# Reordering the front of a routed expert and window attention kernel: router work of the next group ahead of dense work, the table beside the last sends, attention inputs between expert slots

## The chip, the cores and the metric

One core of a Trainium2 chip runs the kernel. The metric is the device time of one execution in microseconds (us). It is the median of three executions: 740.83 us (738.25 to 743.94).

## What is computed

A macaron block on 4096 tokens (16 sequences of 256) of 128 features, all in float32. A mixture-of-experts layer, a window attention layer and the same mixture-of-experts layer again are each added to the stream:

```python
x = x + 0.5 * _L0_ffn_ref(_layernorm(x), ...)
x = x + _L0_attn_ref(_layernorm(x), ...)
x = x + 0.5 * _L0_ffn_ref(_layernorm(x), ...)

# ffn: 8 experts, the best 2 of each token, hidden size 256
logits = jnp.dot(r_in, router_w)              # r_in: x under an RMS norm, scaled
probs = softmax(logits); _, top_k_idx = top_k(logits, 2)
gate0 = einsum('bld,ehd->bleh', x, gating_w[:, 0])
gate1 = einsum('bld,ehd->bleh', x, gating_w[:, 1])
out = einsum('bleh,ehd,ble->bld', gelu(gate0) * gate1, linear_w, combine)

# attention: 16 heads of 8, windows of 64 queries over 128 keys
attn = softmax(where(valid, scores, -1e9)); out = (attn @ v) @ Wo.T + bo
```

## The kernel before

**Tiles.** The tokens form 32 tiles of 128 rows, in 8 groups of `TG` = 4 tiles. Each engine has its own program, written out by hand, and the engines meet only at semaphores, so the order of the calls in each program is the order of the work.

**The front (first layer).** Seven groups are *sent*: each token's row is written twice to a region of device memory that belongs to its expert (`xs_rows`), by indirect DMAs that GpSimd issues, eight to a group (`route`, L399 to L413; a send is L406). Group 0 (`DENSE`) is *dense*: all eight experts are computed for it and added with weights, on data that is on the chip. `ORDER` is (1, 0, 2, ..., 7), with index k below.

For a sent group, TensorE transposes the four tiles (`transposes_of_router`, L509) into one PSUM bank, ScalarE copies them out (`router_rows`, L866), TensorE makes the logits (L517), VectorE scales them, finds the two largest and counts tokens (`first_route`: L1061, L1067, L1070, `one_hot` L1077 to L1087), TensorE sums the counts over partitions (`prefixes`, L526 and L527), and VectorE makes of them the row numbers to which GpSimd sends (`rows_in_regions`, L1094 to L1102). ScalarE also makes the second copy of the rows (`second_rows`, L870) and the normalised rows of the following group (`first_rows`).

The dense work lies between these: for each expert e the gates (`dense_gates`, L806, two halves of two 128x512 products each; a row counts each twice), the gelu on ScalarE (`dense_gate`, L984), the gated rows on VectorE (`dense_gated_rows`, L1394), the products (`dense_products`, L816) and the weighted sum into `X` on VectorE (`dense_sum`, L1402). TensorE's program of a group is:

```python
transposes_of_router(k, g, rows_bank)
logits(k, logits_bank, ...)
prefixes(SENT.index(g), prefixes_bank)     # not for the dense group
dense_step(k)    # products(k - 3), then gates(k - 1), both halves
```

**Between front and first pass.** `totals` (L533) sums the last counts, and `table` (L1127 to L1153) works out on VectorE which expert and which row belong to each of 64 slots. Ahead of it VectorE waits for all dense sums and takes the statistics of the dense tiles; GpSimd (`attention_scales`, L449), ScalarE (`attention_rows`, L927) and TensorE (`stage`, L693 to L705, run by `attend(-4)` to `attend(-2)`) make the attention inputs of the first sequence, and GpSimd masks its queries (`mask_queries`, L441). The SP queue first copies the middle values (`middle_values(0)`, L334 and L335), then writes eight tails of zeros at the ends of the regions (L303), waits for all sends, and loads slots of rows (L315).

**The expert passes.** `ffn(0)` runs 64 slots of 128 rows, `ffn(1)` 72. A slot is a transpose (L543) with its copy (L878), gates (L554), gelu (L883), product with the second half (`gate`, L1169), the down matmuls (L568), the copy out (`result`, L1185) and a scatter to `ys_rows` by GpSimd (L422). Slots are in a ring of `XRING` = 8 buffers; the first eight and the last eight are written out (on ScalarE four and four), the rest is a loop of eight (four). Attention for 32 tiles lies between the two passes. In the second pass the table already stands beside the last group's sends.

Of the kernel before, what the change touches and what calls it, by code (L numbers as in the profile page):

```python
# [54 lines left out]
FIRST = (0, PHASE_SLOTS[0])  # L55
SENDS = (16 * TG * TOPK * len(SENT), 16 * TG * TOPK * (len(SENT) + GROUPS))
# [44 lines left out]
def macaron(nc, x, wq, bq, wk, bk, wv, bv, wo, bo, rscale, rw, experts, pes, consts, picks, out):  # L101
# [8 lines left out]
    with ExitStack() as ctx:  # L110
# [83 lines left out]
        M0, M1 = PS[:, 6, :], PS[:, 7, :]  # L194

# [44 lines left out]
        totals_ready, totals_done, totals_read = sem("totals_ready"), sem("totals_done"), sem("totals_read")  # L240
# [37 lines left out]
        def _(sp):  # L278
# [86 lines left out]
        def _(pool):  # L365
# [49 lines left out]
            def results(ph):  # L415

                with pool.Fori(0, PHASE_SLOTS[ph] // XRING) as i:
                    for r in range(XRING):
                        pool.wait_ge(yo_ready, FIRST[ph] + i * XRING + r + 1)

                        pool.sem_inc(tiles_sent, 1)
                        pool.indirect_dma_start(ys, bass.IndirectOffsetOnAxis(ap=XS[:, r, D:D + 1].bitcast(U32), axis=0),  # L422
                                                YO[:, r, :], None).then_inc(ys_out[r], 16)
# [67 lines left out]
            attention_scales(DENSE)  # L491
            mask_queries(0)
# [9 lines left out]
        def _(pe):  # L502
# [18 lines left out]
            def prefixes(k, bank):  # L521
# [5 lines left out]
                pe.matmul(bank[:, 0:TG * E], ONES, BT[:, 0:TG, :].rearrange("p t e -> p (t e)"), start=False, stop=True)\  # L527
                    .then_inc(px_done, 1)

            def totals(ph, bank):  # L530

                pe.wait_ge(totals_ready, ph + 1)
                pe.matmul(bank[:, TG * E:(TG + 1) * E], ONES, BT[:, 0, :], start=True, stop=True).then_inc(totals_done, 1)  # L533

            def ffn(ph):
# [150 lines left out]
            def stage(i):  # L686
# [3 lines left out]
                if odd:  # L690
                    if seq(s):
                        for a in range(TS):
                            ins = pe.matmul(M0[:, a * P:(a + 1) * P], XAT[:, a * P:(a + 1) * P], WV[:, :],  # L693
                                            start=True, stop=True)
                    if seq(s + 1):
                        if (s + 1) * TS % TG == 0:
                            pe.wait_ge(xa_ready, (s + 1) * TS // TG + 1)
                        for a in range(TS):
                            ins = pe.transpose(M0[:, L + a * P:L + (a + 1) * P], XA[:, (s + 1) * TS % TG + a, :], IDN)
                    if seq(s) or seq(s + 1):  # L700
                        ins.then_inc(vx_done, 1)
                elif seq(s):
                    pe.wait_ge(xat_ready, s + 1)
                    pe.matmul(M0[:, 0:L], WQ[:, :], XAT[:, :], start=True, stop=True)  # L704
                    pe.matmul(M0[:, L:2 * L], WK[:, :], XAT[:, :], start=True, stop=True).then_inc(qk_done, 1)  # L705
# [22 lines left out]
            def router_part(i):  # L728
# [9 lines left out]
                if (g := group(i, -10)) is not None:  # L738
                    prefixes(len(SENT) + g, M1)
# [80 lines left out]
            def dense_step(k):  # L820


                if 0 <= k - 3 < E:
                    dense_products(k - 3)
# [25 lines left out]
            ffn(0)  # L850

# [5 lines left out]
            totals(1, M1)  # L857
# [4 lines left out]
        def _(act):  # L862
# [9 lines left out]
            def ffn(ph):  # L872
# [20 lines left out]
                for s in range(RING):  # L893
# [597 lines left out]
```

## Time and profile before

| | us |
|---|---|
| median of three executions | 740.83 (738.25 to 743.94) |
| the profiled execution | 740.63 |
| its span, first to last instruction | 738.8 |
| start of the gates of slot 0 in the first pass | 152.82 |

The profile records one execution. Its page gives busy time by engine; further views give stretches (busy time of each engine, the granted clock of TensorE as a share of full speed, the DMA share), a timeline (instructions in order, merged where they follow each other), and the chain of work that ended last. In a timeline the columns are start, duration (of the merged instructions together), engine, line, operation, output and input, their shapes and the count; in brackets stands the idle time of the engine before it and what ended that. PE is TensorE, DVE is VectorE, ACT is ScalarE, POOL is GpSimd, and SPq is the DMA queue that SyncE feeds.

### The profile page before, as it was taken

The numbers are of one execution on the slowest core, as the hardware profiler recorded it, in microseconds if no ns is written. First come the engines' busy times: TensorE is split into PE (matmuls) and PEld (weight loads), VectorE is DVE, ScalarE is ACT, GpSimd is POOL, SyncE is SP. The second block draws the span as 40 slices with busy tenths as digits, with TensorE's granted clock in tenths as the row PEclk, the third lists the DMA queues.
The fourth block names the chain that finished last, engine by engine and source line by source line (L and its number), as shares of the span: only waits on it lengthen the run. The fifth ranks groups of instructions, "written<-read, shape, count | busy, mean of one in ns | idle before, by whom it ended". The sixth has DMA issues, their size and how long they took to land.

```text
span 738.8 us, 20771 instructions
## 1 busy us (share of the span) xinstructions
PE 562.2 (76%) x7242; PEld 482.3 (65%) x7243; DVE 415.2 (56%) x1431; ACT 275.8 (37%) x627; POOL 363.0 (49%) x425
## 2 busy tenths in 40 slices
PE   1777686279999976999998989888752499998940
PEld 0444464168888965888877877776542488897830
DVE  6443444435655667668777667564234266665647
ACT  1312211123333323666746565463322133333314
POOL 8744664425555544134545565551507555555530
PEclk9977769579999975999999999998855599999975
DMA  9400110122222212211212111111001222222239
GB/s 278 146 26 32 40 45 32 39 59 73 78 75 78 71 60 72 53 25 47 56 50 59 31 32 39 34 33 34 30 1 50 66 75 80 76 73 76 78 93 277
DMA packets 60134, 49.34 MB, mean 67 GB/s; under 512 B 8736, under 2 KB 53536, under 8 KB 59936
## 3 DMA queue, kind: packets, MB, share of 16 engines
q1 hardware_dynamic: 51872, 31.51, 16.2%
q0 software_dynamic: 8192, 16.86, 6.9%
q8 instruction: 49, 0.80, 0.5%
q14 instruction: 21, 0.17, 0.1%
HBM read 23.55 MB, written 20.59 MB: 60 GB/s over the span
## 4 chain that ended last, share of the span: by engine, by line
PE 57%; issue 18%; DVE 12%; SPq 4%; DMA 3%; ACT 3%; another core or an unknown queue 2%; DVEq 1%; POOL 0%; POOLq 0%; ACTq 0%
PE PS L554 17%; PE PS L568 9%; PE PS L622 5%; PE PS L806 4%; PE PS L616 4%; PE PS L816 3%; PE PS L543 3%; DVE X L1232 3%; DVE MB L1260 3%; PE PS L770 2%; PE PS L612 2%; PE PS L517 1%; PE PS L704 1%; PE PS L768 1%
## 5 line engine op out<-in xcount | busy, mean ns | idle before, releaser
L422 POOL DMA_INDIRECT ys_rows<-YO,XS x136 | 130.9, 963 | 124.6 <-DVE YO L1185 66.6
L554 PE MATMUL PS<-XST,WG 128*128 128x128 f32 x1088 | 154.0, 286 | 6.3 <-DVE WG L1178 4.8
L406 POOL DMA_INDIRECT xs_rows<-XN,IDX x120 | 117.7, 980 | 62.3 <-issue 53.3
L554 PEld LDWEIGHTS PS<-XST,WG 128*128 128x128 f32 x1088 | 136.6, 197 | 14.0 <-ACT XST L878 6.9
L1169 DVE TENSOR_TENSOR AV<-PS,GA 128x256 f32<-128x256 f32 x136 | 57.7, 424 | 98.7 <-ACT GA L883 72.7
L1260 DVE TENSOR_REDUCE MB<-PS 128x8 f32<-128x1024 f32 x64 | 78.2, 1222 | 57.6 <-PE PS L612 43.5
L568 PE MATMUL PS<-EXP,AV 128*128 x544 | 85.3, 280 | 9.0 <-DVE AV L1169 7.9
L883 ACT ACTIVATE GA<-PS 128x256 f32<-128x256 f32 x136 | 52.3, 385 | 103.6 <-PE PS L554 66.0
L616 PE MATMUL PS<-QM,K 32*128 32x128 f32 x1024 | 81.4, 292 | 12.5 <-DVE MB L1260 10.8
L622 PE MATMUL PS<-MOP,PICKS 32*128 32x128 f32 x1024 | 79.9, 290 | 4.0 <-issue 3.7
L907 ACT ACTIVATE PT<-PS 128x1024 f32<-128x1024 f32 x64 | 64.4, 1023 | 46.4 <-remote 18.5
L616 PEld LDWEIGHTS PS<-QM,K 32*128 32x128 f32 x1024 | 67.4, 193 | 19.7 <-issue 19.6
L568 PEld LDWEIGHTS PS<-EXP,AV 128*128 128x128 f32 x544 | 72.5, 194 | 10.9 <-issue 10.8
L622 PEld LDWEIGHTS PS<-MOP,PICKS 32*128 32x128 f32 x1024 | 66.5, 192 | 12.8 <-issue 10.8
L1178 DVE COPY WG<-EXP 128x512 f32 x136 | 61.9, 456 | 12.9 <-issue 10.3
L878 ACT COPY XST<-PS 128x128 f32<-128x128 f32 x136 | 36.1, 266 | 85.4 <-PE PS L543 76.3
L612 PE MATMUL PS<-K,QM 32*128 32x128 f32 x768 | 61.6, 292 | 4.8 <-DVE MB L1260 4.4
L543 PE MATMUL PS<-CN,XS 128*128 128x128 f32 x136 | 40.6, 298 | 31.3 <-DMA XS<-xs_rows 29.0
L612 PEld LDWEIGHTS PS<-K,QM 32*128 32x128 f32 x768 | 52.1, 198 | 6.1 <-DVE MB L1260 4.7
L441 POOL TENSOR_TENSOR QM<-QS,CN 128x256 f32<-128x256 f32 x64 | 38.6, 635 | 29.7 <-ACT QS L922 29.6
L379 POOL TENSOR_TENSOR rstd_rt<-vareps_rt,NHALF 128x4 f32<-128x4 f32 x8 | 8.3, 1036 | 80.3 <-DVE vareps_rt L1041 80.3
L1185 DVE COPY YO<-PS 128x128 f32<-128x128 f32 x136 | 38.5, 283 | 10.7 <-PE PS L568 9.1
(172 smaller groups left out, 899.9 us busy)
## 6 DMA issues: line engine op xcount, KB each, us to landing
XS<-xs_rows SPq DMA_DIRECT2D x136, 64.5 KB
VM<-VM SPq DMA_DIRECT2D x32, 128.0 KB, 2.4
XN<-ys_rows SPq DMA_DIRECT2D x16, 256.0 KB, 5.2
YG<-ys_rows SPq DMA_DIRECT2D x14, 256.0 KB
EXP<-experts SPq DMA_DIRECT2D x1, 3072.0 KB, 11.2
ys_rows<-YO,XS POOLq DMA_INDIRECT x136
X<-x SPq DMA_DIRECT2D x4, 512.0 KB, 6.4
xs_rows<-XN,IDX POOLq DMA_INDIRECT x120
```

The costliest lines, as they stand in the source:

```text
L406: pool.indirect_dma_start(xs, bass.IndirectOffsetOnAxis(ap=IDX[:, place, c, i:i + 1], axis=0), XN[:, c, place, i, :], None).then_inc(scatt ...
L422: pool.indirect_dma_start(ys, bass.IndirectOffsetOnAxis(ap=XS[:, r, D:D + 1].bitcast(U32), axis=0), YO[:, r, :], None).then_inc(ys_out[r], 16)
L543: pe.transpose(XTP[r % 2], XS[:, r, 0:D], IDN).then_inc(xt_done, 1)
L554: ins = pe.matmul(HPS[r % 2][:, c * P:(c + 1) * P], WG[r % 2][:, c * P:(c + 1) * P], XST[r % 2][:, :], start=True, stop=True)
L568: ins = pe.matmul(YPS[r % 2], AV[r % 2][:, c * P:(c + 1) * P], EXP[:, bass.ds(o + (GW + c * D), D)], start=(c == 0), stop=(c == 1))
L612: return pe.matmul(ABANK[a % 2][:, v * P:(v + 1) * P], queries(t, a, v), window(t, a, v), start=True, stop=True)
L616: return pe.matmul(BBANK[a][:, v * P:(v + 1) * P], window(t, a, v), queries(t, a, v), start=(v == 0), stop=False, skip_group_check=True)
L622: return pe.matmul(BBANK[a][:, v * P:(v + 1) * P], SEL[strip(a), pick, :], MOP[t % 2][strip(a), 0, :], start=False, stop=True, skip_group_ ...
L907: return act.activation(PT[t % 2][:, 2 * half:2 * half + 2, :], PS[:, 2 + 2 * half:4 + 2 * half, :], ACT.Exp)
L1169: dve.tensor_tensor(AV[r % 2][:, :], HPS[r % 2][:, HID:GW], GA[r % 2][:, :], ALU.mult)\
L1178: dve.tensor_copy(WG[r % 2][:, :], EXP[:, bass.ds(o, GW)]).then_inc(wg_ready, 1)
L1260: return dve.tensor_reduce(out, PS[:, 0:2, :].rearrange("p a (v k) -> p a v k", k=P), AX_X, ALU.max, negate=True)
```

## The change

Six edits, all in the order of work in the front, except where said.

1. **TensorE.** The transposes and logits of groups k = 0 and 1 come first. In the loop the prefixes of k are followed by the transposes and logits of k + 1, and then by the dense step. The dense step makes the products of expert k - 2 instead of k - 3. ScalarE's program is turned round in the same way: the copies of k + 1, then the rows of k + 2, then the gelu.
2. **Totals** are a third matmul in the last group's prefixes, and one more addition in `one_hot` makes their input. `totals` and its semaphores are gone. This holds for the second pass too.
3. **VectorE** makes the dense sum one group earlier (k - 3), gated rows after the row numbers, and `table(0)` ahead of the last dense sums and gated rows. The sum of expert 7 stands within `ffn(0)`, behind the first two column copies.
4. **The dense tiles' attention inputs** move into the first slots of `ffn(0)`: statistics after slots 0 and 1, moments after 2 (VectorE), scales after the scatter of slot 3 (GpSimd), rows at slots 7 and 8 (ScalarE), the three stages at slots 10, 12 and 14 (TensorE) and 11, 13 and 15 (ScalarE), in PSUM bank 4, and the masking of queries after the scatter of slot 14 (GpSimd).
5. **Written-out slots**: in the first pass 16 instead of 8 (ScalarE 16 instead of 4), in the second 8 on all engines.
6. **SP**: `middle_values(0)` moves from ahead of `ffn(0)` to behind the first loads of results.

```diff
-            middle_values(0)
             ffn(0)
             for g in (1, 2):
                 for c in range(TOPK):
                     load_results(g, c)
+            middle_values(0)
...
+                for s in range(WRITTEN[ph] * XRING):
+                    result(s // XRING, s % XRING)
+                    if ph == 0 and s == 3:
+                        attention_scales(DENSE)
+                    if ph == 0 and s == 14:
+                        mask_queries(0)
+                with pool.Fori(WRITTEN[ph], PHASE_SLOTS[ph] // XRING) as i:
...
-            attention_scales(DENSE)
-            mask_queries(0)
             exponentials(0)
...
+                if last:
+                    ins = pe.matmul(bank[:, TG * E:(TG + 1) * E], ONES, BT[:, TG, :], start=True, stop=True)
+                ins.then_inc(px_done, 1)
...
-                for r in range(XRING):
-                    step(0, r)
-                with pe.Fori(1, n // XRING - 1) as i:
+                for s in range(WRITTEN[ph] * XRING):
+                    if ph == 0 and s == 0:
+                        pe.wait_ge(dense_added, TG * E)
+                    step(s // XRING, s % XRING)
+                    if ph == 0 and s in (10, 12, 14):
+                        i = s // 2 - 9
+                        stage_bank_free(i)
+                        stage(i, EARLY)
+                with pe.Fori(WRITTEN[ph], n // XRING - 1) as i:
...
-                if 0 <= k - 3 < E:
-                    dense_products(k - 3)
+                if 0 <= k - 2 < E:
+                    dense_products(k - 2)
...
+            def router_rows(k):
+
+                transposes_of_router(k, ORDER[k], rows_bank)
+                logits(k, logits_bank, XD if ORDER[k] == DENSE else XNT)
+
+            router_rows(0)
+            router_rows(1)
             for k, g in enumerate(ORDER):
-                transposes_of_router(k, g, rows_bank)
-                logits(k, logits_bank, XD if g == DENSE else XNT)
                 if g != DENSE:
-                    prefixes(SENT.index(g), prefixes_bank)
+                    prefixes(SENT.index(g), prefixes_bank, k == GROUPS - 1)
+                if 1 < k + 1 < GROUPS and k > 0:
+                    router_rows(k + 1)
...
                 dense_step(k)
-            for k in range(GROUPS, E + 3):
+            for k in range(GROUPS, E + 2):
                 dense_step(k)
-                if k == GROUPS:
-                    totals(0, prefixes_bank)
             pe.wait_ge(px_used, len(SENT))
-            pe.wait_ge(totals_read, 1)
-
-            for i in range(-4, -1):
-                attend(i)
-            pe.wait_ge(dense_added, TG * E)
+            ffn(0)
             pe.wait_ge(v_ready, 1)
             pe.wait_ge(xat_ready, 2)
-            ffn(0)
...
+                written = WRITTEN[ph] * XRING
+                for s in range(written):
+                    step(s, s % RING)
+                    if ph == 0 and s in (7, 8):
+                        attention_rows(DENSE, s - 7)
+                    if ph == 0 and s in (11, 13, 15):
+                        stage((s - 1) // 2 - 9, EARLY)
...
+            router_rows(0, ROUTER[0], XNT[:, :])
+            second_rows(ORDER[0])
+            router_rows(1, ROUTER[0], XD)
+            first_rows(2)
+            for k in range(1, GROUPS):
+                if k + 1 < GROUPS:
+                    router_rows(k + 1, ROUTER[0], XNT[:, :])
+                    second_rows(ORDER[k + 1])
+                if k + 2 < GROUPS:
+                    first_rows(k + 2)
+                dense_gate(k - 1)
+            dense_gate(E - 1)
             ffn(0)
...
+                        if ph == 0 and fixed and s < 2:
+                            dve.wait_ge(dense_added, TG * E)
+                            input_stats(DENSE, s)
+                        if ph == 0 and fixed and s == 2:
+                            moments(LN, slice(0, TG), -1.0).then_inc(lnvar_ready, 1)
...
                 gate_columns(0, 0)
                 gate_columns(1, 1)
+                if ph == 0:
+                    dense_sums(E + 2)
                 gate(0, 0)
...
+                dense_rows(k)
             table(0)
+            for k in range(GROUPS, E + 2):
+                dense_sums(k)
+                dense_rows(k)
             ffn(0)
```

## Rows read from the trace of the kernel before

**Rows 1.** The page, part 1: busy time, share and instructions of each engine.

```profile
PE 562.2 (76%) x7242; PEld 482.3 (65%) x7243; DVE 415.2 (56%) x1431; ACT 275.8 (37%) x627; POOL 363.0 (49%) x425
```

**Rows 2.** Stretches: length, busy of PE, PEld, DVE, ACT, POOL; clock; DMA share, GB/s.

```profile
38.63:105.76 67.13, 47.76 (x184) 33.99 (x185) 25.38 (x155) 16.76 (x31) 34.22 (x36) 0.75 0.11 35
105.76:127.70 21.94, 17.90 (x86) 13.34 (x86) 9.53 (x27) 2.56 (x3) 11.95 (x13) 0.87 0.13 40
127.70:152.82 25.12, 5.07 (x15) 3.17 (x15) 9.35 (x31) 3.88 (x11) 8.69 (x7) 0.51 0.15 39
567.29:577.60 10.31, 0.00 (x0) 0.00 (x0) 7.05 (x20) 0.00 (x0) 8.17 (x8) 0.50 0.29 84
```

**Rows 3.** Timeline of TensorE, one group of the front.

```profile
72.95 0.60 PE L509 MATMUL PS<-CN,XN 128*128 128x128 f32 x4
74.32 1.03 PE L517 MATMUL PS<-RWS,XNT 128*128 128x8 f32 x8 [0.77 <-ACT XNT L866]
78.11 0.61 PE L526 MATMUL PS<-IND,CN 128*128 128x32 f32 x2 [2.76 <-DVE BT L1083]
...
79.22 3.75 PE L816 MATMUL PS<-EXP,PT 128*128 128x128 f32 x16
82.77 4.24 PE L806 MATMUL PS<-PT,EXP 128*128 128x512 f32 x8
```

**Rows 4.** Timeline of TensorE, marks in the front and slot 0's gates.

```profile
27.25 6.46 PE L806 MATMUL PS<-PT,EXP 128*128 128x512 f32 x8
...
38.63 0.60 PE L526 MATMUL PS<-IND,CN 128*128 128x32 f32 x2 [2.69 <-DVE BT L1083]
...
105.76 0.61 PE L526 MATMUL PS<-IND,CN 128*128 128x32 f32 x2 [2.75 <-DVE BT L1083]
...
114.33 1.95 PE L816 MATMUL PS<-EXP,QM 128*128 128x128 f32 x16
116.11 3.60 PE L806 MATMUL PS<-PT,EXP 128*128 128x512 f32 x8
...
123.51 2.02 PE L816 MATMUL PS<-EXP,QM 128*128 128x128 f32 x16 [1.79 <-DVE X L1402]
...
152.82 1.91 PE L554 MATMUL PS<-XST,WG 128*128 128x128 f32 x8
```

**Rows 5.** Timeline of VectorE, one group and the table's ends.

```profile
75.46 0.19 DVE L1061 TENSOR_TENSOR LGS<-PS,stok_all 128x32 f32<-128x32 f32 x1 [8.64 <-PE PS L517]
...
77.95 1.12 DVE L1402 SCALAR_TENSOR_TENSOR X<-PS,DW,X 128x128 f32<-128x128 f32 x4
78.99 1.21 DVE L1394 TENSOR_TENSOR QM<-PS,PT 128x1024 f32<-128x1024 f32 x1
...
129.67 0.17 DVE L1127 COPY END<-PS 128x8 f32<-128x8 f32 x1
...
135.99 0.20 DVE L1153 CAST WOFI<-EID 128x72 int32<-128x72 f32 x1
```

**Rows 6.** Timeline of GpSimd: first send, and the last group's first and eighth.

```profile
25.52 1.16 POOL L406 DMA_INDIRECT xs_rows<-XN,IDX  x1 [0.80 <-issue]
...
115.14 0.96 POOL L406 DMA_INDIRECT xs_rows<-XN,IDX  x1 [3.90 <-issue]
...
123.99 0.96 POOL L406 DMA_INDIRECT xs_rows<-XN,IDX  x1 [0.30 <-issue]
```

**Rows 7.** Chain that ended last, in order: start, us, what; between table and first slot.

```profile
139.27 0.54 SPq L334
```

**Rows 8.** Timelines of SP and TensorE at the start of the second pass.

```profile
568.15 10.50 SPq L303 DMA_DIRECT2D xs_rows<-FILL  x8
...
582.70 0.45 PE L543 MATMUL PS<-CN,XS 128*128 128x128 f32 x1 [15.46 <-DMA XS<-xs_rows]
```

**Rows 9.** Stretches, down matmuls (L568, four a slot) alone: written-out slots, looped slots.

```profile
156.11:160.46 4.35, 1.83 (x13) 1.58 (x14) 1.00 0.18 47
184.40:225.34 40.94, 14.73 (x96) 12.63 (x97) 1.00 0.28 77
```

More of the change, by code:

```diff
@@ L519, in logits, with prefixes @@
                 ins.then_inc(lg_done, 1)
-            def prefixes(k, bank):
+            def prefixes(k, bank, last):
                 need(pe, px_used, k)
@@ L526, in prefixes @@
                 pe.matmul(bank[:, 0:TG * E], BEFORE, IND[:, :, :].rearrange("p t e -> p (t e)"), start=True, stop=False)
[L527 to L533, printed above, removed]
+                ins = pe.matmul(bank[:, 0:TG * E], ONES, BT[:, 0:TG, :].rearrange("p t e -> p (t e)"), start=False, stop=True)
+                if last:
+                    ins = pe.matmul(bank[:, TG * E:(TG + 1) * E], ONES, BT[:, TG, :], start=True, stop=True)
+                ins.then_inc(px_done, 1)
             def ffn(ph):
@@ L684, in stage_bank_free, with stage @@
                     pe.wait_ge(k_ready, s + 1)
-            def stage(i):
+            def stage(i, bank=M0):
                 s, odd = (i + 1) // TS + 1, (i + 1) % TS
@@ L692, in stage @@
                         for a in range(TS):
-                            ins = pe.matmul(M0[:, a * P:(a + 1) * P], XAT[:, a * P:(a + 1) * P], WV[:, :],
+                            ins = pe.matmul(bank[:, a * P:(a + 1) * P], XAT[:, a * P:(a + 1) * P], WV[:, :],
                                             start=True, stop=True)
@@ L698, in stage @@
                         for a in range(TS):
-                            ins = pe.transpose(M0[:, L + a * P:L + (a + 1) * P], XA[:, (s + 1) * TS % TG + a, :], IDN)
+                            ins = pe.transpose(bank[:, L + a * P:L + (a + 1) * P], XA[:, (s + 1) * TS % TG + a, :], IDN)
                     if seq(s) or seq(s + 1):
@@ L703, in stage @@
                     pe.wait_ge(xat_ready, s + 1)
-                    pe.matmul(M0[:, 0:L], WQ[:, :], XAT[:, :], start=True, stop=True)
-                    pe.matmul(M0[:, L:2 * L], WK[:, :], XAT[:, :], start=True, stop=True).then_inc(qk_done, 1)
+                    pe.matmul(bank[:, 0:L], WQ[:, :], XAT[:, :], start=True, stop=True)
+                    pe.matmul(bank[:, L:2 * L], WK[:, :], XAT[:, :], start=True, stop=True).then_inc(qk_done, 1)
             def small_moves(i):
@@ L738, in router_part @@
                 if (g := group(i, -10)) is not None:
[L739 removed]
+                    prefixes(len(SENT) + g, M1, g == GROUPS - 1)
             def router_part_used(i):
@@ L892, in ffn @@
                 rows(0, 0)
-                for s in range(RING):
-                    step(s, s)
-                with act.Fori(1, n // RING - 1) as i:
+                written = WRITTEN[ph] * XRING
[5 more added lines that the diff above has]
+                        stage((s - 1) // 2 - 9, EARLY)
+                with act.Fori(written // RING, n // RING - 1) as i:
                     for r in range(RING):
@@ L915, in stage @@
                     if seq(s):
-                        spread_values(s).then_inc(v_ready, 1)
+                        spread_values(s, bank).then_inc(v_ready, 1)
                     if seq(s + 1):
-                        act.copy(XAT[:, :], M0[:, L:2 * L]).then_inc(xat_ready, 1)
+                        act.copy(XAT[:, :], bank[:, L:2 * L]).then_inc(xat_ready, 1)
                 elif seq(s):
@@ L1081, in one_hot @@
                     step(dve.tensor_tensor(IND[:, :, :], OH[:, 0, tiles(g), :], OH[:, 1, tiles(g), :], ALU.add))
-                    for i in range(TG - 1):
+                    sums = TG if last else TG - 1
+                    for i in range(sums):
                         ins = dve.tensor_tensor(BT[:, i + 1, :], BT[:, i, :], IND[:, i, :], ALU.add)
-                        if i < TG - 2:
+                        if i < sums - 1:
                             step(ins)
@@ L1101, in rows_in_regions @@
                 dve.tensor_reduce(IDX[:, place, :, :], OHP[:, :, :, :], AX_X, ALU.max).then_inc(idx_ready, 1)
-                ins = dve.tensor_tensor(BT[:, 0, :], BT[:, TG - 1, :], IND[:, TG - 1, :], ALU.add)
-                if last:
-                    ins.then_inc(totals_ready, 1)
-                else:
-                    step.later(ins)
+                if not last:
+                    step.later(dve.tensor_tensor(BT[:, 0, :], BT[:, TG - 1, :], IND[:, TG - 1, :], ALU.add))
             def weigh(ph):
@@ L1202, in ffn @@
                 gate_columns(1, 1)
+                if ph == 0:
+                    dense_sums(E + 2)
                 gate(0, 0)
                 gate_columns(2, 2)
-                ffn_round(0)
-                with dve.Fori(1, n // XRING - 1) as i:
+                for i in range(WRITTEN[ph]):
+                    ffn_round(i)
+                with dve.Fori(WRITTEN[ph], n // XRING - 1) as i:
                     ffn_round(i)
@@ L1301, in attend @@
                 if (g := group(i, -10)) is not None:
-                    one_hot(g)
+                    one_hot(g, last=g == GROUPS - 1)
                 if blk(i - 4):
@@ L1425, in _ @@
                     part_shifts(PARTS - 1)
-            for k in range(GROUPS, E + 4):
-                dense_step(k)
-            dve.wait_ge(dense_added, TG * E)
-            input_stats(DENSE, 0)
-            input_stats(DENSE, 1)
-            moments(LN, slice(0, TG), -1.0).then_inc(lnvar_ready, 1)
+                dense_rows(k)
             table(0)
+            for k in range(GROUPS, E + 2):
+                dense_sums(k)
+                dense_rows(k)
             ffn(0)
```

63 lines of the change are left out of this document (25 added, 38 removed).

## Prediction

> **What bounds the kernel now.** I read the page first. Its busy shares say that TensorE is used for 76% of the span and no engine is full [rows 1]. That average hides stages, so I cut the span into stretches. The change touches only the front: up to the first expert pass, which begins at 152.82 us with the first gate matmuls of slot 0 [rows 4]. There the kernel spends 67.13 us on five groups (from the prefixes of the second sent group to those of the last), 21.94 us from the last prefixes to the end of the dense work, and then 25.12 us in which TensorE is busy for 5.07 us at a granted clock of 0.51 [rows 2].
>
> The timeline of one group shows what those 13.4 us a group are [rows 3]. Transposes start at 72.95, logits at 74.32 and end at 75.35; then TensorE waits 2.76 us, because VectorE first scales, ranks and counts these logits [rows 5]; at 78.11 the prefixes, at 79.22 the products of one expert (3.75 us), at 82.77 the gates of another (4.24 us). The same products without a wait ahead of them take 1.95 us (1.78 to the next row) and the gates 3.60 us [rows 4]. So the wait costs twice: its 2.76 us, and the lower of TensorE's two clock levels afterwards, 1.2 in place of 2.4 GHz, for all products and part of the gates. That is why the mean granted clock in these five groups is 0.75 [rows 2].
>
> GpSimd's sends are not the limit now: eight in a row start 1.265 us apart (115.14 to 123.99, seven steps), so a group takes 10.12 us of the 13.4 [rows 6]. But the last group's sends start at 115.14, 8 us after its prefixes, since the second copy of its rows stands on ScalarE behind a gelu.
>
> The 25.12 us behind the dense work are one serial chain [rows 5, 7]: statistics of the dense tiles, the table (129.67 to 136.19), the attention inputs on TensorE and ScalarE beside it, then the SP queue, which stands at the first middle-value copy until 139.27, and only then fills eight tails and loads the first slot.
>
> **The change, part by part.** The sum is made against the profiled run, 738.8 us of span and 740.63 us in all, 0.2 us under the median of 740.83.
>
> *a) The start.* Two groups' transposes and logits now stand ahead of the first prefixes. One such pair takes 2.4 us [rows 3], by my estimate 3.6 us at the lower clock of the start. The VectorE wait hides some 2.7 of it, so the first prefixes and the first send (25.52, [rows 6]) come about 1 us later, near 26.6. Expert 0's gates (27.25 now, [rows 4]) get another pair ahead of them and start near 28.9. They end near 35, and the prefixes of the second sent group follow at once, since their logits were ready before: 35.0 in place of 38.63 [rows 4]. **-3.6 us.**
>
> *b) Five groups.* A group's TensorE work is then prefixes 1.1, transposes with the copy and logits 2.4 (the 0.77 us wait for ScalarE's copy stays), products, gates. With both at the upper clock: 3.5 + 1.78 + 3.44 = 8.7 us (products from 114.33 to 116.11; gates 3.44, the 3.60 less the overlap with what follows [rows 4]). With the speeds of [rows 3]: 3.5 + 3.55 + 4.1 = 11.2 us. Is the wait really covered? Logits end 3.5 us into the group before; VectorE needs 2.7 (75.46 to 78.11, [rows 3, 5]) and 1.12 for the dense sum, so it is done at 7.4 of 8.7 us. Yes, by a little. Products e need the gated rows of e+1 (1.21 us, [rows 5]), which VectorE now makes behind the prefixes: about 3.2 us in, against 3.5. Also just covered; if these two fail, a group costs up to 1 us more. The long wait that precedes the fall of the clock is gone, but short waits and small matmuls stay between the dense blocks, some 3.5 us in a row. I take the middle, 10.0 us, since the clock should fall in some groups and not in all. 5 x 10.0 = 50 against 67.13: **-17.1 us** (-11 to -23.5). The last prefixes then start at 35 + 50 = 85.
>
> *c) From the last prefixes to slot 0*, now 152.82 - 105.76 = 47.06 us. Two paths race.
> Dense path: px 1.3, the row indices 0.75, gated rows 1.2, then the table, 6.5 us (129.67 to 136.19, [rows 5]), now ahead of the last sums and gated rows; dense sum 1.12 and gated rows 1.21 end at 12.1. TensorE meanwhile does one set of products and gates (5.2 to 7.6 us from 3.3 on) and waits for the table. Then products and gates (5.2 to 7.9), gated rows 1.2, products (1.9 to 3.6 in [rows 3, 4]) and sum 1.1 end at 22 to 24.5. I take 23.
> Send path: the copy of the rows now stands ahead of the gelu, so GpSimd never waits long. From 26.6: seven groups of 10.12, one power of 1 us and some tenths between groups give 99. If instead the groups come every 11.2 us, the last sends begin at 93 and end at 103. The second pass shows the rest, since there the table already lies beside the last sends [rows 8]: tails are issued from 568.15 for 10.50 us, and the first transpose starts at 582.70, 14.6 us after the first tail. Here tails may be issued from 85 + 4, so slot 0 is in at 104.
> The dense path ends later, at 85 + 23 = 108. So 47.06 becomes 23: **-24.1 us.** The SP wait of [rows 7] is no part of it any more, and the middle-value copy moves behind the first result loads; its reader comes several attention steps later, so it costs nothing (2.4 us if that cover failed).
>
> The table beside the sends has a price on GpSimd. In the second pass eight sends take 8.17 us busy beside 7.05 us of VectorE work, where alone they take 8 x 0.96 = 7.7 [rows 2, 6]: half a microsecond. The Trainium skill, DMA: Bandwidth & Descriptors (section SWDGE vs HWDGE vs iDMA), says that GpSimd writes such descriptors into SBUF state which VectorE can lock it out of in its two-port mode. If all 6.5 us of table were such a lock, the sends would end at 105.5 and slot 0 would be in near 109, one microsecond behind the dense path, for 698 us in all; the row shows a small share of that, so the sum stays.
>
> *d) Inside the first pass.* Added between the slots: TensorE's attention inputs, which with two transposes make the 5.07 us at half clock of [rows 2], so 2.3 us at full; VectorE's statistics and moments, now the 1.9 us from the last dense sum at 127.7 to the table at 129.67, of which I estimate that the slots' slack absorbs half, so 1; ScalarE's part of its 3.88 us and GpSimd's of its 8.69 us in the same row, both with slack in a slot and a ring of eight slots behind them: nothing (3 us if the ring ran dry). Removed: eight more slots are written out. Written-out slots take 4.35 / 3 = 1.45 us, looped ones 40.94 / 24 = 1.71 [rows 9], so 8 x 0.26 = 2.1 back. Where exactly the slow entry of the loops goes is open, about 1 us either way. Net **+1 us** (-2 to +4).
>
> *e) The totals* in the last prefixes: in the second pass a matmul of 0.3 and an addition of 0.2 replace a round trip, but the sends start later by as much. Zero, 0.5 either way.
>
> Sum: -3.6 - 17.1 - 24.1 + 1 = -43.8; 740.6 - 43.8 = **697 us**.
>
> **Rivals.**
> *The lower clock stays.* Every group costs 11.2 us: last prefixes at 91, dense path 24.5, slot 0 at 115.5, which is 7.5 later than forecast: 704 to 708. For it: 3.5 us of thin work between dense blocks, and the mean granted clock of 0.75 in these groups [rows 2]. Against: from 114.33 to 125.5 products and gates with waits under 2 us kept the full speed.
> *GpSimd becomes the bound.* With 8.7 us a group the last prefixes are at 78.5 and the dense path ends at 101; the sends end at 99 whatever TensorE does and slot 0 is in near 103.5. Saved: 49.3, so 692 us.
> *The dense work gains, but slots slow down* (the other side): slot 0 starts early, but waits for the inserted work let the first pass run at the lower clock. The gates of slot 0 took 1.91 us there [rows 4] where a whole slot takes 1.45, so I estimate 2.8 us a slot against 1.71; 64 slots would cost 70 us and make 767. It decides from 41 slots on. Nothing in the looped part (granted clock 1.00 [rows 9]) speaks for it: the inserts end with slot 15.
> *The order does not help*: if logits of the next group still had to wait behind the dense block for a bank or a copy, b) is zero and 714 remains. I see no such wait: the row copy and the logits bank are released before.
>
> **How the numbers follow.** Forecast 0.66, low clock or one uncovered wait 0.17, GpSimd bound 0.10, order without effect 0.03, slots slow 0.02, others 0.02. The range takes in the first three: 740.6 - 49.5 - 2 = 689 below, 740.6 - 36.8 + 4 = 708 above. Within 1% of before is what this kernel's measurement can hardly tell from no change; for that, or for slower, nearly all of c) would have to fail: faster 0.96, same 0.02, slower 0.02.
>
> **What would show it.** Second sent group's prefixes near 35; prefixes of successive groups 9 to 11 us apart with no VectorE wait over 1 us ahead of them; last send near 99 to 103; TensorE idle 1 to 4 us beside the table and nowhere else for long; slot 0's gates at 108 (103 to 116), released by the dense sums; the looped slots unchanged at 1.7 us; the second half of the kernel as long as before. I am wrong if TensorE waits again in every group, if slot 0 waits for a load, or if slots 0 to 15 take over 30 us.

## The result, and the profile after

| | before | after |
|---|---|---|
| median | 740.84 us | 710.16 us |
| lowest to highest of 10 runs | 735.47 to 745.32 | 704.67 to 716.39 |
| profiled run, span | 740.63, 738.8 | 709.69, 707.6 |
| ratio (95% interval) | | 0.957 (0.953 to 0.962) |

The change makes the kernel 4.3% faster. Forecast were 697 us, 689 to 708; the time lies 2 us above the range. Executions of one kernel fall into a faster and a slower state; medians here and below take in all of them, ratios with their intervals only the faster ones. The page's part 1 of the changed kernel, which answers to [rows 1]: TensorE is busy 8 us less in all, GpSimd as long as before.

```profile
PE 554.6 (78%) x7242; PEld 478.9 (68%) x7243; DVE 414.4 (59%) x1431; ACT 275.1 (39%) x627; POOL 364.0 (51%) x425
```

The front in two stretches, from the second sent group's prefixes to the last ones, and from there to slot 0's gates (columns as in [rows 2]):

```profile
34.08:96.86 62.78, 46.79 (x202) 35.03 (x200) 27.84 (x163) 16.70 (x31) 40.40 (x42) 0.78 0.14 44
96.86:120.28 23.42, 15.42 (x74) 10.57 (x72) 14.11 (x38) 2.40 (x4) 14.01 (x10) 0.93 0.27 74
```

The second line is what was forecast. The first is not: five groups take 62.78 us, where 50 was forecast and 67.13 was measured before. TensorE's timeline shows one good group and one bad one:

```profile
34.08 0.30 PE L535 MATMUL PS<-IND,CN 128*128 128x32 f32 x2
34.22 0.39 PE L536 MATMUL PS<-BT,CN 128*128 128x32 f32 x2
34.44 0.63 PE L518 MATMUL PS<-CN,XN 128*128 128x128 f32 x4
35.84 1.03 PE L526 MATMUL PS<-RWS,XNT 128*128 128x8 f32 x8 [0.77 <-ACT XNT L876]
36.72 2.03 PE L828 MATMUL PS<-EXP,PT 128*128 128x128 f32 x16
38.59 3.60 PE L818 MATMUL PS<-PT,EXP 128*128 128x512 f32 x8
42.03 0.30 PE L535 MATMUL PS<-IND,CN 128*128 128x32 f32 x2
...
42.39 0.64 PE L518 MATMUL PS<-CN,XN 128*128 128x128 f32 x4
50.13 1.84 PE L526 MATMUL PS<-RWS,XNT 128*128 128x8 f32 x8 [7.10 <-ACT XNT L876]
51.83 3.76 PE L828 MATMUL PS<-EXP,QM 128*128 128x128 f32 x16
```

The first group takes 7.95 us, less than the forecast's best case of 8.7, with nothing but the 0.77 us wait for the row copy. In the second that same wait is 7.10 us, and the products behind it run at the lower of TensorE's two clock levels (granted clock 0.50, 3.76 us against 2.03). The prefixes stand at 34.08, 42.03, 59.61, 70.72, 84.15 and 96.86; the waits for the copy in the last four groups are 7.10, 2.30, 3.59 and 2.23 us.

The wait names ScalarE's copy L876 as its releaser. But the copy had itself been waiting. ScalarE's and VectorE's timelines at that place:

```profile
47.85 1.02 ACT L1000 ACTIVATE PT<-PS 128x1024 f32<-128x1024 f32 x1 [10.10 <-remote]
49.40 0.58 ACT L876 COPY XNT<-PS 128x512 f32<-128x512 f32 x1 [0.52 <-remote]
```

```profile
45.43 1.13 DVE L1423 SCALAR_TENSOR_TENSOR X<-PS,DW,X 128x128 f32<-128x128 f32 x4 [2.88 <-remote]
49.34 0.28 DVE L1108 TENSOR_TENSOR OHP<-OH,PS 128x32 f32<-128x32 f32 x2 [2.78 <-remote]
```

The transposes that L876 copies stand in TensorE's rows from 42.39 to 43.03 us, and the copy starts at 49.40. The gelu L1000 waits for a gate matmul of 38.59 to 40.5 and starts at 47.85; the dense sum L1423 waits for products that end at 38.75 and starts at 45.43. "Remote" is the profile's word where it finds no work that ended just before the wait did. (Its ends of matmuls are modelled, not taken.) This kernel has one core, so the word says only that TensorE's work looks long done when its reader goes on. The semaphore events of the trace say the same directly (worked out per signalling matmul: its recorded end, and when its semaphore rose):

```
signal of            matmul ends   semaphore rises   late
logits L526             36.87           38.45         1.6
products L828           38.76           44.97         6.2
gates L818, first       40.47           47.83         7.4
gates L818, second      42.19           49.26         7.1
prefixes L536           42.55           49.32         6.8
transposes L518         43.02           49.38         6.4
```

Before 36 us each signal was 0.01 us late, although GpSimd had been sending since 26.37. What ran beside the late ones is in GpSimd's timeline: the first group's eight sends, one power, and the next group's eight with no idle time over 0.31 us until 47.57 us. The products' signal rises within that row, the first gates' 0.3 us behind it, the last three 1.7 to 1.8 us behind it.

```profile
35.43 0.96 POOL L408 DMA_INDIRECT xs_rows<-XN,IDX  x1 [0.31 <-issue]
36.41 1.09 POOL L397 TENSOR_TENSOR EX<-EULER,DL 128x4 f32<-128x4 f32 x1
37.71 1.03 POOL L408 DMA_INDIRECT xs_rows<-XN,IDX  x1 [0.20 <-issue]
...
46.62 0.95 POOL L408 DMA_INDIRECT xs_rows<-XN,IDX  x1 [0.30 <-issue]
50.79 0.96 POOL L408 DMA_INDIRECT xs_rows<-XN,IDX  x1 [3.22 <-ACT XN L880]
```

Once known, the pattern is found in the kernel before too, in the last part of the attention. VectorE's timeline there has one idle time of 13 us, and GpSimd's has eight sends in a row just ahead of it:

```profile
539.11 0.26 DVE L1267 RECIPROCAL RD<-PS 128x16 f32<-128x16 f32 x1 [13.13 <-PE PS L725]
```

```profile
524.96 1.04 POOL L406 DMA_INDIRECT xs_rows<-XN,IDX  x1 [0.16 <-issue]
526.30 0.96 POOL L406 DMA_INDIRECT xs_rows<-XN,IDX  x1 [0.30 <-issue]
...
533.89 0.96 POOL L406 DMA_INDIRECT xs_rows<-XN,IDX  x1 [0.30 <-issue]
```

In that row a signal of TensorE was 8.1 us late.

### The profile page after: what moved, and what is told of

It reads as the page before. It is cut to its first block, busy times and chain, and to the rows that moved or that the text cites. A ratio compares the mean times of both kernels' runs of the same rounds, so it can differ in the third digit from the quotient of the medians.

```text
span 707.6 us, 20679 instructions
## 1 busy us (share of the span) xinstructions
PE 554.6 (78%) x7242; PEld 478.9 (68%) x7243; DVE 414.4 (59%) x1431; ACT 275.1 (39%) x627; POOL 364.0 (51%) x425
## 4 chain that ended last, share of the span: by engine, by line
PE 58%; DVE 13%; issue 10%; another core or an unknown queue 5%; DMA 4%; ACT 4%; SPq 2%; POOL 2%; DVEq 0%; POOLq 0%; ACTq 0%
PE PS L560 16%; PE PS L574 8%; PE PS L634 6%; PE PS L628 5%; DVE MB L1278 3%; DVE X L1250 3%; PE PS L782 3%; PE PS L549 2%; PE PS L526 2%; PE PS L828 2%; ACT XN L942 2%; PE PS L624 2%; PE PS L818 2%; PE PS L737 2%
## 5 line engine op out<-in xcount | busy, mean ns | idle before, releaser
L560 PE MATMUL PS<-XST,WG 128*128 128x128 f32 x1088 | 151.4, 283 | 5.2 <-DVE WG L1188 3.2
L408 POOL DMA_INDIRECT xs_rows<-XN,IDX x120 | 118.1, 984 | 47.5 <-issue 33.2
L560 PEld LDWEIGHTS PS<-XST,WG 128*128 128x128 f32 x1088 | 134.2, 194 | 11.9 <-ACT XST L888 5.4
L628 PE MATMUL PS<-QM,K 32*128 32x128 f32 x1024 | 81.7, 293 | 11.2 <-DVE MB L1278 8.8
L574 PEld LDWEIGHTS PS<-EXP,AV 128*128 128x128 f32 x544 | 72.1, 193 | 16.2 <-issue 16.0
L634 PEld LDWEIGHTS PS<-MOP,PICKS 32*128 32x128 f32 x1024 | 67.2, 193 | 12.9 <-issue 10.7
```

The lines of the kernel that those rows point to most:

```text
L408: pool.indirect_dma_start(xs, bass.IndirectOffsetOnAxis(ap=IDX[:, place, c, i:i + 1], axis=0), XN[:, c, place, i, :], None).then_inc(scatt ...
L560: ins = pe.matmul(HPS[r % 2][:, c * P:(c + 1) * P], WG[r % 2][:, c * P:(c + 1) * P], XST[r % 2][:, :], start=True, stop=True)
L574: ins = pe.matmul(YPS[r % 2], AV[r % 2][:, c * P:(c + 1) * P], EXP[:, bass.ds(o + (GW + c * D), D)], start=(c == 0), stop=(c == 1))
L628: return pe.matmul(BBANK[a][:, v * P:(v + 1) * P], window(t, a, v), queries(t, a, v), start=(v == 0), stop=False, skip_group_check=True)
L634: return pe.matmul(BBANK[a][:, v * P:(v + 1) * P], SEL[strip(a), pick, :], MOP[t % 2][strip(a), 0, :], start=False, stop=True, skip_group_ ...
```

## The experiments

Two theories were set against each other. A: a row of sends on GpSimd holds TensorE's signals back. B: TensorE runs too far ahead of its last blocking wait (the change took one blocking wait a group away), sends or not. C, the weaker third: the lower clock alone. Each edit is against the changed kernel unless another is named.

### No sends beside the groups

```diff
+            dense_exponentials()
+            pool.wait_ge(dense_added, TG * E)
             for k, g in enumerate(SENT):
-                if k == 1:
-                    dense_exponentials()
                 route(k, g)
```

> The changed kernel, but GpSimd starts none of the first pass's 48 sends before the dense tiles' last sums are added (the dense exponentials go first). Nothing is left out; the total is of no interest, since all sends then come behind the groups. Read are the five intervals between prefixes of the sent groups, 7.95, 17.58, 11.11, 13.43 and 12.71 us in the changed kernel. Theory A (a run of sends on GpSimd holds back TensorE's signals): with no send in the front, no signal of TensorE comes more than 1 us after its matmul's end, the waits for a remote releaser are gone, the logits' wait for the row copy is 0.8 us in each group, and the intervals are 8 to 9.5 us. Theory B (TensorE's queue runs too far ahead of its last blocking wait, sends or not): the stalls stay, TensorE still waits about 7 us at about 50 us, and the intervals stay within 1 us of what they were. Theory C (only the lower clock is to blame): no wait changes, intervals change only with the granted clock, none falls by more than 2 us.

Measured: the prefixes in TensorE's timeline,

```profile
33.15 0.30 PE L535 MATMUL PS<-IND,CN 128*128 128x32 f32 x2
41.10 0.30 PE L535 MATMUL PS<-IND,CN 128*128 128x32 f32 x2
49.05 0.30 PE L535 MATMUL PS<-IND,CN 128*128 128x32 f32 x2
58.64 0.30 PE L535 MATMUL PS<-IND,CN 128*128 128x32 f32 x2
66.59 0.30 PE L535 MATMUL PS<-IND,CN 128*128 128x32 f32 x2
74.55 0.30 PE L535 MATMUL PS<-IND,CN 128*128 128x32 f32 x2
```

Four intervals of 7.95 or 7.96 us and one of 9.59, 41.4 us in all against 62.8. The one of 9.59 has no long wait either; the granted clock was 0.50 in it from 52.1 to 55.5 us. Every signal in the front is 0.01 us late, and the waits for the copy are 0.77. TensorE's order and its depth are the same as in the changed kernel, so B falls, and C with it, since the waits themselves are gone. (759.4 us in all, since the 56 sends now come behind; they take 70.7 us without a gap, and slot 0's gates stand 4.9 us behind the last.)

### A blocking wait given back

```diff
                 if 0 <= k - 2 < E:
                     dense_products(k - 2)
+                    pe.wait_ge(dense_down, k - 1)
                 if 0 <= k - 1 < E:
                     dense_gates(k - 1, False)
```

> The changed kernel with one added wait per group: TensorE, ahead of each expert's gates, waits until its products of the step before have signalled. Nothing is left out. Theory A (sends hold the signals): the wait itself ends only with the send run, TensorE waits there instead of before the logits, and the time is 710 us or up to 8 us more. Theory B (too many instructions behind the last blocking wait): the wait breaks the run up, late signals of 6 to 8 us go, each wait costs under 1 us, the five intervals add up to 50 to 56 us instead of 62.8, and the time is 699 to 705 us.

Measured: 719.90 us, ratio to the kernel before 0.967 (0.963 to 0.971), a little above the 710 to 718 that A allowed. The new wait is no wait of under 1 us, as B has it, but stands as long as the signal is held:

```profile
43.36 2.93 PE L818 MATMUL PS<-PT,EXP 128*128 128x512 f32 x3 [5.72 <-remote]
```

TensorE here waits for its own products until 5.67 us after their recorded end, and goes on in the middle of a row of sends (37.40 to 47.30 us). So the held signals need not all wait for the end of the row.

### Breaks between the sends

```diff
                 for i in range(TG):
                     send_tile(place, i)
+                    if pause:
+                        need(pool, pauses, TG * k + i)
+                        pool.memset(PAUSE[:, :], 0.0).then_inc(pauses, 1)
```

(`pause` is true in the first pass's groups only.)

> The changed kernel with a fill of 128x2000 values of a spare buffer on GpSimd behind every second send of the first pass, four per group. Nothing is left out; the groups get longer by the fills (an estimate of 1.5 to 4 us each), so read are the signals and waits, not the total. Theory A in its form that a signal comes through as soon as GpSimd isn't issuing sends: TensorE's signals are at most about 3 us late (two sends of 1.27 us and a little), none 6 to 8 us. Theory A in a form in which any busy GpSimd holds them: lateness as before or longer. Theory B (TensorE's queue): late signals of 6 to 8 us stay where they were against TensorE's own work.

Measured: GpSimd's timeline, and two groups' prefixes in TensorE's,

```profile
45.20 0.96 POOL L410 DMA_INDIRECT xs_rows<-XN,IDX  x1 [0.30 <-issue]
46.16 1.78 POOL L420 MEMSET PAUSE<- 128x2000 f32 x1
48.11 0.96 POOL L410 DMA_INDIRECT xs_rows<-XN,IDX  x1 [0.17 <-issue]
```

```profile
64.62 0.30 PE L540 MATMUL PS<-IND,CN 128*128 128x32 f32 x2
72.58 0.30 PE L540 MATMUL PS<-IND,CN 128*128 128x32 f32 x2
```

No signal in the front is more than 0.3 us late, and the intervals are 7.95 us but for one of 16, in which VectorE waited for the exponentials that now stood behind more fills. So GpSimd's being busy is not the cause; sends that follow each other closely are. A break of about 2 us after two sends is enough. 737.3 us in the one run, since 28 fills of 1.78 us lengthen GpSimd's row. The breaks also make the sends fewer in a given time, so this run does not tell whether the row or the rate counts.

With shorter and rarer breaks:

> As the run with fills of 128x2000 behind every second send, but with fills of 128x500: by the 1.78 us that 2000 values took, an estimate of 0.45 us each, of which 0.3 us lengthen the row of sends (28 fills in the first pass, 8 us in all). Nothing is left out. In the run in which all sends were held back, slot 0's gates stood 4.9 us behind the last send's end, so with signals on time slot 0 is set by the sends: they start at 26.4 us, 56 of them take 70.7 us, the exponentials 1, the fills 8, that ends at 106 to 107 us, and slot 0's gates are at 111 to 112 instead of 120.28. If so short a break lets TensorE's signals through: 700 to 704 us, no signal over 3 us late. If it does not: signals 5 to 8 us late as in the changed kernel, 710 to 718 us.

> One fill of 128x1000 on GpSimd in the middle of each group's eight sends, behind the fourth (7 fills, an estimate of 0.9 us each, 5 us in all beyond the usual gaps). Nothing is left out. In the changed kernel signals came late only some 5 us or more into an unbroken row of sends. If a row of four with a break of about 1 us behind it stays below that point: slot 0's gates at 108 to 110, 698 to 702 us. If breaks have to be as long as the 1.8 us of the earlier run, or as frequent: signals still 3 to 7 us late, 708 to 716 us.

Both missed in time, on a chip on which the kernel before took 751.00: 722.85 us, ratio 0.970 (0.963 to 0.977), and 725.00, ratio 0.969 (0.960 to 0.978), both above the changed kernel's 0.957, which was not measured on this chip. With 0.5 us behind each pair signals were up to 4.1 us late, and slot 0's gates stood at 114.06 in place of 120.28; with 0.95 us behind the fourth send up to 9.5 us late. A break of 0.95 us after four sends does not release them. Why the first of the two is not faster, with slot 0 6 us earlier, stays open.

### The table's place, and the inputs' place

```diff
-            table(0)
             for k in range(GROUPS, E + 2):
                 dense_sums(k)
                 dense_rows(k)
+            table(0)
```

> The changed kernel with only the table's place undone: VectorE works it out behind the dense tiles' last sums and gated rows, not ahead of them. Nothing is left out. The table took 6.6 us on VectorE (99.62 to 106.22) and the dense tiles' last sum ended at 118.93, before the first slot's gates at 120.28. If the dense sums end the front, putting the table behind them costs slot 0 the table's 6.6 us less the about 3 us that TensorE's waits for VectorE give back: 712 to 717 us. If the last sends or the loads of the first tiles end it, 710 us as before.

Measured: 718.57 us, ratio 0.967 (0.962 to 0.971), so some 7 us are lost, where 712 to 717 us was expected: the table's own 6.6, as if nothing came back from TensorE's waits for VectorE.

> The changed kernel with only the dense tiles' attention inputs put back ahead of slot 0 (statistics, scales, rows, three input stages, the value moves), in VectorE's, GpSimd's, ScalarE's, TensorE's and SyncE's order of before. Nothing is left out. In the kernel before the chain from the last dense sum to the table was 10 to 12 us of such work, and here it stands between the last dense sum (118.93) and slot 0's gates. If it was on the path as the prediction has it: slot 0's gates at 128 to 133 and 717 to 723 us. If the slots had room for it only at their own cost, so that moving it gained little: 710 to 713 us.

Measured: ratio 0.994 (0.988 to 1.000), 27 us above the changed kernel at the level of 741 us for the kernel before: nearly all of the change's gain. It was expected at 7 to 13. The chain of waits gives both parts:

```profile
121.52 0.87 DVE X L1418 x3
124.52 1.05 POOL rstd_ln L456
125.88 1.66 ACT XA L935 x4
...
131.86 1.23 PE PS L699 x4
133.94 0.54 SPq L336
...
142.14 1.84 DMA xs_rows<-FILL
145.33 1.73 DMA XS<-xs_rows
```

The inputs end at 133.9, 13.6 us later than slot 0's gates in the changed kernel, just above the 8 to 13 that was expected. Then the SP queue, which waited for the last of them at the middle-value copies, starts the tails and the first tile's load, and slot 0's transpose starts at 146.37: 12.4 us more. The expectation had counted the work and not what stands behind it in SP's queue.

### The slots without their sends

> The changed kernel without the 80-odd result sends of the first pass's slots: GpSimd only counts each tile, and the results that the attention loads are zeros written ahead of the slots by 16 direct transfers. This leaves out the routed experts' output of the first pass, so the output is another. Read is the time of a slot in the first pass, 1.71 us in the changed kernel's looped slots against 1.45 in the written-out ones. If the sends' hold on TensorE's signals costs there too: 1.45 to 1.5 us a slot, no signal over 0.3 us late, and the time 15 to 22 us less than 710. If the slot is bound by VectorE or TensorE itself: 1.68 to 1.72 us, and within 3 us of 710.

Measured, in one run, whose output is another, as it leaves out the 64 sends of results: of 203 signals of TensorE in this pass none is over 0.3 us late, where a quarter to a third are in the changed kernel (up to 3.6 us). The pass, from the first transpose to the last, takes 98.6 us against 112.4. A slot takes 1.58 to 1.59 in the loop up to slot 55; the expected 1.45 to 1.5 was too low. The gain is largest in slots 8 to 23, which hold the attention's inputs: 25.6 us against 33.5.

### The same cure where it is free

Behind the row of sends at 494 to 504 us GpSimd has nothing to do until 522, so breaks cost nothing there.

```diff
                     send_tile(g, part)
+                    if g in (4, 5):
+                        pause(2000)
```

> The changed kernel once more, on the chip of the other three runs, so that they can be set against it and not only against the kernel before: a ratio of 0.953 to 0.962 to the kernel before, as in its first measurement, whatever the level of this chip.

> The changed kernel with a fill of 128x2000 (1.78 us) on GpSimd behind each pair of sends of the attention's groups 4 and 5, nothing else. Nothing is left out. In the changed kernel eight sends stood in a row at 493.99 to 503.9 us, TensorE's signals in them came up to 8.1 us late, VectorE was idle 13.13 us and the block took about 8 us more than its neighbours; GpSimd had no work behind them until 522. If the row of sends is what holds the signals: none over 2.5 us late there, that idle time is 5 to 7 us, the stretch of attention is 6 to 10 us shorter and the time is 700 to 704 on a chip on which the changed kernel takes 710 (ratio 0.986 to 0.992 to it). If TensorE is slow there for a cause of its own: within 2 us of the changed kernel.

> Both spacings: fills of 128x500 behind each pair of the first pass's sends (slot 0's gates stood at 114.06 us with them, 120.28 without) and of 128x2000 behind those of the attention's groups 4 and 5. Nothing is left out. If both places cost by the same mechanism and neither hides the other: 12 to 16 us less than the changed kernel, 694 to 698 on a chip on which that takes 710. If the first pass takes back what the front gains (the slots with the attention's inputs in them took 2.05 to 2.17 us in both runs): as the run with the attention's fills alone.

> The kernel before the change, with fills of 128x2000 behind each pair of sends of the attention's groups 4 and 5. Nothing is left out. The late signals are in the kernel before too (eight sends in a row at 524.96 to 534.85 us, signals up to 8.1 us late), so if the sends cause them it gets faster by 6 to 10 us, a ratio of 0.986 to 0.992. If the late signals belong to the change's new order: within 2 us.

| kernel | median, us | ratio to the kernel before (742.45) |
|---|---|---|
| changed, again | 710.55 | 0.955 (0.949 to 0.960) |
| breaks in the attention | 695.01 | 0.937 (0.932 to 0.942) |
| the same, and 0.5 us breaks in the front | 696.36 | 0.938 (0.933 to 0.943) |
| before, breaks in the attention | 728.16 | 0.983 (0.977 to 0.988) |

Eight fills of 1.78 us take about 2% off both kernels: by the ratios some 13 us off each, where 6 to 10 was expected. VectorE's timeline of the kernel before with them, at the place of the 13.13 us:

```profile
516.82 0.26 DVE L1277 RECIPROCAL RD<-PS 128x16 f32<-128x16 f32 x1 [1.37 <-PE PS L735]
525.29 0.26 DVE L1277 RECIPROCAL RD<-PS 128x16 f32<-128x16 f32 x1 [5.43 <-issue]
534.46 0.26 DVE L1277 RECIPROCAL RD<-PS 128x16 f32<-128x16 f32 x1 [1.22 <-PE PS L735]
```

That block took 16.2 us and now takes 8.5, while the next goes from 7.5 to 9.2; no signal there is over 2.3 us late. The second pass starts 11.2 us earlier (571.46 for 582.70). In the changed kernel the six blocks of this part go from 57.1 to 46.6 us. Only 6.2 of these 10.5 us come from the row of eight; 5.0 come from the two blocks ahead of it, where a row of six sends had made signals up to 4.1 us late, and 0.7 us are lost between them. The 13 us of the ratios, each of which is good to some 4 us, are not clearly more.

The 0.5 us breaks in the front bring the groups to 43.4 us (62.8), with no signal over 1.7 us late this time, and again no time, where 12 to 16 us under the changed kernel was expected if both cures added up. TensorE's timeline of that kernel shows half of the reason:

```profile
97.67 2.05 PE L840 MATMUL PS<-EXP,QM 128*128 128x128 f32 x16 [1.32 <-DVE QM L1427]
113.60 0.45 PE L561 MATMUL PS<-CN,XS 128*128 128x128 f32 x1 [13.87 <-DMA XS<-xs_rows]
```

The dense work is done at 99.7, and slot 0 then waits for its rows until 113.60, because the sends and their breaks last until 109.6: GpSimd has become the bound. So 19 us gained in the groups leave 6 at slot 0. Why even these do not show in the median stays open; the two ratios, 0.937 and 0.938, are each good to 0.005, so a gain of 4 us would not be seen.

## Why the prediction missed

Step by step, in the profiled runs:

- **a) The start**: forecast 35.0 for the second sent group's prefixes, measured 34.08. First send 26.6, measured 26.37. Right, 0.9 us better.
- **b) Five groups** at 10.0 us, 50 in all: measured 62.78. **This is the step that failed**, by 12.8 us. Its picture of the order was right: VectorE's work is indeed covered (the 2.76 us wait of [rows 3] is gone), and a group without disturbance takes 7.95, less than the best case of 8.7, since prefixes that were put at 1.1 us take 0.36 at the upper clock. What it took for granted is that a result is there when its matmul is done. "Is the wait really covered?" was answered by adding durations; but the copy, the counts and the gated rows started when TensorE's signal came, up to 7.4 us later. The run with no sends beside the groups shows the cause, by 41.4 us for the same work in the same order, and the run with breaks shows it from the other side. So the late signals, with the lower clock that follows them, cost 21.4 us. That the miss is only 12.8 is luck: 10.0 us a group was 8.6 us too much in all for undisturbed groups, and hid the rest. The forecast's own sign of being wrong was met: TensorE waited for the row copy 7.10, 2.30, 3.59 and 2.23 us in four of the five groups.
- **c) Last prefixes to slot 0** in 23: measured 23.42. Right in length, and the dense path ends it, as said. The send path was not as forecast: the sends end at 109.8, not at 99 to 103, as GpSimd, which by the forecast "never waits long", stands idle 3.22, 1.60, 3.26, 3.01 and 1.60 us ahead of the last five groups. The table costs 7 us where it was, the inputs with their SP wait 27, which is more than c) itself gained; they overlap with each other and with the sends, so they do not add up. The table beside the sends lengthens them by half a microsecond, as said: their eight times add up to 8.2 us, and to 7.7 in the run with the table behind them. The Trainium skill, DMA: Bandwidth & Descriptors (section SWDGE vs HWDGE vs iDMA), tells of such a lock; at full it would have made slot 0 wait for the sends, and here slot 0 waits for the last dense sum.
- **d) The first pass and the rest** +1: from slot 0's gates to the end of the device time it is 589.4 us against 587.8, so +1.6. The sum is right and its make is not. The first eight slots gain 1.1 us, slots 8 to 23 take 33.5 us against 28.7, and the attention, 320.2 us against 321.6, gives some back. The run without result sends shows that the sends bear a part of that too: 25.6 us for these slots.
- **e)** Too small to be seen.

The errors: -0.9 + 12.8 + 0.4 + 0.6 = 12.9, and 697 + 12.9 = 709.9 against 709.69. (One reading in the prediction is off, and nothing hangs on it: the last group's sends start 9.4 us behind the start of its prefixes, 105.76 to 115.14, not 8.) The rival "the lower clock stays" is near in time (704 to 708) and partly in its picture: the granted clock in the groups is 0.78, hardly above the 0.75 of [rows 2]. But it was mostly the effect. In the run without sends the clock fell once in the five groups, from 52.1 to 55.5, for 1.6 us of time. In the changed kernel a wait of 7 us empties TensorE, the clock goes down to its lower level at 46.7, and the next products take 3.76 us.

Could it have been seen ahead? The front of before did not show it: there TensorE waited for VectorE in each group anyway, GpSimd paused 2.6 to 9.0 us between groups, and no signal was over 2.2 us late. But the row of eight sends at 524.96 us with a 13.13 us idle time behind it was in the trace, in a part that the change does not touch and that I had not read.

## What to carry to other kernels

When a reader starts long after its matmul's recorded end and the profile names "remote" or "issue" on a kernel of one core, look at what GpSimd does beside it; where indirect sends stand in an unbroken row, TensorE's results may reach the others 6 to 10 us late, and a sum of durations over a handoff does not hold. Break up such rows first where GpSimd is idle afterwards: eight small fills were worth some 13 us here, the whole reordering 31. Where GpSimd's row is itself near the limit, the breaks cost what they give.

When an instruction is moved in a queue, count what stands behind its wait: nearly half of the cost of putting the inputs back was SP's.

## What the runs showed that was not expected

TensorE's signals depend on GpSimd's sends. Without sends they rise 0.01 us after the recorded end, in the front and in the slots alike. One pair of sends in the attention makes some of them 1.2 to 2.3 us late, until about 0.5 us behind the pair's end; a row of six makes some 4.1 us late; eight or more in a row make some of them 6 to 10.7 us late (10.7 in the run with the inputs put back), the last until 1.4 to 1.8 us behind the row. But not each row does: in the changed kernel the sixteen sends from 525.55 to 547.5 us, beside which TensorE had only a few small matmuls, delayed nothing. Fills of GpSimd delay nothing. Which part of a send does it, its making on GpSimd, its packets or its semaphore when it lands, no run separates.

Whether TensorE's work itself is held while its rows look finished, or the signal alone, is not settled for the front. In the attention the rows speak for the work. At 529 to 534 us in the kernel before, sixteen matmuls L622 come in small batches, with gaps for which the profile shows no wait:

```profile
529.17 0.58 PE L622 MATMUL PS<-MOP,PICKS 32*128 32x128 f32 x5
530.61 0.50 PE L622 MATMUL PS<-MOP,PICKS 32*128 32x128 f32 x4 [0.86 <-issue]
531.34 0.37 PE L622 MATMUL PS<-MOP,PICKS 32*128 32x128 f32 x1 [0.23 <-issue]
532.05 0.81 PE L622 MATMUL PS<-MOP,PICKS 32*128 32x128 f32 x4 [0.35 <-issue]
533.47 0.59 PE L622 MATMUL PS<-MOP,PICKS 32*128 32x128 f32 x2 [0.60 <-issue]
```

With breaks between the sends the same sixteen (L632 there) stand in one piece:

```profile
522.87 1.33 PE L632 MATMUL PS<-MOP,PICKS 32*128 32x128 f32 x16
```

The DMA engines were not full beside the late signals of the front: their share was 0.16 in that stretch (37.7 to 47.5 us).
